# Turning a third of a graph's adjacency on TensorE instead of by DMA, in a four-layer graph network

### What is the reference?

```python
# layer 0
s = adj_f @ x[:, 0]; s = where(sum(adj, axis=1) > 0, s, 0)
y = relu(x @ w_self.T + s[:, None] * sum(w_neigh, axis=1)[None, :])
# layer 1 (graph attention, 4 heads), its projection and scores
h = (x @ W).reshape(N, 4, 128).transpose(1, 0, 2)
si, sj = einsum('hnd,d->hn', h, a[:128, 0]), einsum('hnd,d->hn', h, a[128:, 0])
# ... softmax over leaky_relu(si + sj) masked by adj, times h, elu
# layer 2: the same with 8 heads; layer 3: mean over neighbours and three matrices
```

### What does the change do?

The first 1024 columns of the adjacency (8 of 26 tiles) no longer go through the DMA transpose. Their bytes, with 64 added, are read as words of four bytes, TensorE turns them, and ScalarE copies them to `adjT` as 16-bit numbers and takes the 64 off again. These eight tiles lie in `adjT` as fours, the others as pairs, and readers go by `sources`. The parts of a row become 1024, 1152 and 1152 wide. The score weights stand between the two halves of the projection's weights, so that one set of matmuls of 264 and one of 256 columns gives both. The weights of layer 1 are loaded ahead of those of the neighbour term, and the score weights are computed ahead of the neighbour row. A load of weights for a later fold in layer 1's stage moves from tile T - 4 to T - 14.

```diff
-PARTS = [(0, 1112), (1112, 1112), (2224, 1104)]
+QUADS = 2
+QT = 4 * QUADS
+SHIFT = 64
+PARTS = [(0, QT * P), (QT * P, 1152), (QT * P + 1152, 1152)]
...
+def sources(adjT, j, lo, hi):
+    if j < QT:
+        return quads(adjT)[:, j // 4, lo:hi, j % 4]
+    return adjT[:, j // 2, lo:hi, j % 2]
...
 # SP: order of loads
             sp.dma_start(wself, matrix("L0_gnn_w_self")).then_inc(wself_in, 16)
+                sp.dma_start(acol, w["L1_gnn_a"].rearrange("(i p) b -> p (i b)", p=P)).then_inc(acol_in, 16)
+            for i in range(2):
+                sp.dma_start(w1[i], matrix("L1_gnn_W")[:, :, i * D // 2:(i + 1) * D // 2]).then_inc(w1_in, 16)
             sp.dma_start(wneigh, matrix("L0_gnn_w_neigh")).then_inc(wneigh_in, 16)
...
-                sp.dma_start_transpose(cols16[:, :, t * P:(t + 1) * P], rows8[b][:].bitcast(U16)).then_inc(cols_in[b], 16)
+                sp.dma_start_transpose(cols16[:, :, t * P:(t + 1) * P], rows8[b][:, QT * P:].bitcast(U16)).then_inc(cols_in[b], 16)
...
 # TensorE
-                for k in range(K):
-                    nc.tensor.matmul(p_h[:], x1T[:, k, :], w1[:, k, :], start=(k == 0), stop=(k == K - 1))
...
-                for k in range(K):
-                    last = nc.tensor.matmul(p_s[:, 0, :], x1T[:, k, :], w1a[:, k, :], start=(k == 0), stop=(k == K - 1))
-                last.then_inc(h_done, 1)
+                for half, lo, wide in ((p_h, 0, D // 2 + 2 * H), (p_h2, D // 2 + 2 * H, D // 2)):
+                    for k in range(K):
+                        last = nc.tensor.matmul(half[:, 0:wide], x1T[:, k, :], w1x[:, k, lo:lo + wide],
+                                                start=(k == 0), stop=(k == K - 1))
+                    last.then_inc(h_done, 1)
+
+            def turn_rows(t, b):
+                pe.wait_ge(conv_done, NPART * t + 1)
+                if t == 0:
+                    pe.wait_ge(nrow_ready, 1)
+                else:
+                    pe.wait_ge(turned_read, t)
+                for g in range(QUADS):
+                    last = nc.tensor.transpose(p_rho[:, g * P:(g + 1) * P],
+                                               rows8[b][:, g * 4 * P:(g + 1) * 4 * P].bitcast(F32), ident[:])
+                last.then_inc(turned_done, 1)
...
             project0(0)
+            attention_columns()
             neighbour_row()
             transpose0(1, 1)
-            attention_columns()
+            turn_rows(0, 0)
             for t in range(T):
                 transpose1(t, t % 2)
                 if exists(t + 1):
...
                 project1(t)
+                if exists(t + 1):
+                    turn_rows(t + 1, (t + 1) % 2)
...
 # ScalarE
-                nc.scalar.activation(rows8[b][:, lo:lo + width], rows[k], ACT.Copy,
+                nc.scalar.activation(rows8[b][:, lo:lo + width], rows[k], ACT.Copy, bias=float(SHIFT) if k == 0 else 0.0,
                                      accum_out=deg2[b][:, k:k + 1]).then_inc(conv_done, 1)
+
+            def turned_rows(t):
+                act.wait_ge(turned_done, t + 1)
+                nc.scalar.activation(quad16[:, :, 2 * t * P:2 * (t + 1) * P],
+                                     p_rho[:, 0:QUADS * P].bitcast(U16).rearrange("p (g c) -> p g c", g=QUADS),
+                                     ACT.Copy, bias=-float(SHIFT * 257)).then_inc(turned_read, 1)
...
-                nc.scalar.copy(scores[:, t, 0:2 * H], p_s[:, 0, :]).then_inc(score_done, 1)
-                nc.scalar.copy(h[:, t, :, 0:d], p_h[:].rearrange("p (h d) -> p h d", d=d)).then_inc(h_ready, 1)
+                nc.scalar.copy(scores[:, t, 0:2 * H], p_h[:, D // 2:D // 2 + 2 * H]).then_inc(score_done, 1)
+                for i, bank in enumerate((p_h, p_h2)):
+                    act.wait_ge(h_done, 2 * t + 1 + i)
+                    nc.scalar.copy(h[:, t, 2 * i:2 * i + 2, 0:d],
+                                   bank[:, 0:D // 2].rearrange("p (h d) -> p h d", d=d)).then_inc(h_ready, 1)
...
             for t in range(1, T):
                 root(t)
+                turned_rows(t)
                 if exists(t + 1):
                     convert(t + 1, (t + 1) % 2, 0)
                 projected(t - 1)
...
-            P2.sync(sp, fold, T - 4)
+            P2.sync(sp, fold, T - 14)
```

More of the change, by code:

```diff
@@ L76, in nodes, with quads @@
 def nodes(a, t, lo=0, hi=P):
-    n0 = 2 * P * (t // 2) + t % 2
-    return a[n0 + 2 * lo:min(n0 + 2 * hi - 1, N):2]
+    step = 4 if t < QT else 2
+    n0 = step * P * (t // step) + t % step
+    return a[n0 + step * lo:min(n0 + step * (hi - 1) + 1, N):step]
+def quads(adjT):
+    flat = adjT[:, 0:QT // 2, :, :].rearrange("p (g b) n c -> p g (b n c)", g=QUADS)
+    return flat.rearrange("p g (n q) -> p g n q", q=4)
+def sources(adjT, j, lo, hi):
+    if j < QT:
+        return quads(adjT)[:, j // 4, lo:hi, j % 4]
+    return adjT[:, j // 2, lo:hi, j % 2]
 def exists(t):
@@ L245, in tiled @@
             return ap.rearrange("p (k c) -> p k c", k=K)
-        rest = sb("rest", [P, 2 * PARTS[0][1] + NP])
+        rest = sb("rest", [P, PARTS[1][1] + PARTS[2][1] + NP])
         rows = [shared[:, 0:PARTS[0][1]].bitcast(I32), rest[:, 0:PARTS[1][1]].bitcast(I32),
                 rest[:, PARTS[1][1]:PARTS[1][1] + PARTS[2][1]].bitcast(I32)]
-        x0row = rest[:, 2 * PARTS[0][1]:2 * PARTS[0][1] + NP]
-        w0, w1 = sb("w0", [P, K, D]), sb("w1", [P, K, D])
-        w1a = sb("w1a", [P, K, 2 * H])
+        x0row = rest[:, PARTS[1][1] + PARTS[2][1]:]
+        w0, w1x = sb("w0", [P, K, D]), sb("w1", [P, K, D + 2 * H])
+        w1, w1a = [w1x[:, :, 0:D // 2], w1x[:, :, D // 2 + 2 * H:]], w1x[:, :, D // 2:D // 2 + 2 * H]
         nrow = shared[:, PARTS[0][1]:PARTS[0][1] + D]
@@ L260, in layer0_block @@
         s2 = [sb(f"s2_{i}", [P, NPART]) for i in range(2)]
-        deg2 = [sb(f"deg2_{i}", [P, NPART]) for i in range(2)]
+        deg2 = [sb(f"deg2_{i}", [P, NPART + 1]) for i in range(2)]
         s1 = sb("s1", [P, 1])
@@ L275, in layer0_block @@
         p_x, p_y, p_x1, p_h = pb("px", [P, D]), pb("py", [P, D]), pb("px1", [P, D]), pb("ph", [P, D])
-        p_s, p_rho = pb("ps", [P, K, 2 * H]), pb("prho", [P, D])
+        p_h2, p_rho = pb("ph2", [P, D]), pb("prho", [P, D])
+        p_w1a = p_h2[:, 0:K * 2 * H].rearrange("p (k c) -> p k c", k=K)
         p_w = [pb(f"pw{i}", [P, D]) for i in range(2)]
@@ L309, in layer0_block @@
         x1_t = scr["x1"].rearrange("(t p) c -> t p c", p=P)
-        cols16 = adjT[:].rearrange("p b i two -> p b (i two)").bitcast(U16)
+        cols16 = adjT[:, QT // 2:, :, :].rearrange("p b i two -> p b (i two)").bitcast(U16)
+        quad16 = quads(adjT).rearrange("p g n q -> p g (n q)").bitcast(U16)
+        turned_done, turned_read = sem("turned_done"), sem("turned_read")
         block = ctx.enter_context(nc.Block())
@@ L325, in _ @@
             sp.dma_start(wself, matrix("L0_gnn_w_self")).then_inc(wself_in, 16)
+            with nc.allow_non_contiguous_dma("the attention vector, laid over partitions"):
+                sp.dma_start(acol, w["L1_gnn_a"].rearrange("(i p) b -> p (i b)", p=P)).then_inc(acol_in, 16)
+            for i in range(2):
+                sp.dma_start(w1[i], matrix("L1_gnn_W")[:, :, i * D // 2:(i + 1) * D // 2]).then_inc(w1_in, 16)
             sp.dma_start(wneigh, matrix("L0_gnn_w_neigh")).then_inc(wneigh_in, 16)
@@ L356, in _ @@
                 load_rows(0, k)
-            with nc.allow_non_contiguous_dma("the attention vector, laid over partitions"):
-                sp.dma_start(acol, w["L1_gnn_a"].rearrange("(i p) b -> p (i b)", p=P)).then_inc(acol_in, 16)
-            sp.dma_start(w1[:], matrix("L1_gnn_W")).then_inc(w1_in, 16)
             features(1, 1)
@@ L394, in _ @@
             nc.gpsimd.memset(ones[:], 1.0).then_inc(consts, 1)
+            for b in range(2):
+                nc.gpsimd.memset(deg2[b][:, NPART:NPART + 1], -float(SHIFT * QT * P))
             nc.gpsimd.memset(rows[-1][:, PARTS[-1][1] - 1:PARTS[-1][1]], 0).then_inc(pads_zero, 1)
@@ L398, in late @@
                 if t == 4:
-                    pool.wait_ge(h_done, 1)
+                    pool.wait_ge(h_done, 2)
                 pool.wait_ge(x1_ready, t + 1)
@@ L438, in attention_columns @@
             def attention_columns():
-                pe.wait_ge(w1_in, 16)
+                pe.wait_ge(w1_in, 32)
                 for i in range(H):
@@ L445, in attention_columns @@
                     for k in range(K):
-                        last = nc.tensor.transpose(p_w[i % 2][:, k * P:(k + 1) * P], w1[:, k, i * P:(i + 1) * P], ident[:])
+                        last = nc.tensor.transpose(p_w[i % 2][:, k * P:(k + 1) * P], w1[i // 2][:, k, (i % 2) * P:(i % 2 + 1) * P],
+                                                   ident[:])
                     last.then_inc(w1T_done, 1)
@@ L451, in attention_columns @@
                     for i in range(H):
-                        last = nc.tensor.matmul(p_s[:, k, 2 * i:2 * i + 2], w1T[:, i, k * P:(k + 1) * P], acol,
```

(55 more changed lines are left out.)

### Where does the old version spend its time?

The page is one execution under the profiler, slowest core; times in us unless marked ns, Lnnn a source line. Parts: engine busy times, 40 slices in busy tenths (PEclk is TensorE's granted clock), DMA queues, the critical chain, the costliest instruction groups (busy, mean ns, idle before and its releaser), DMA issues. The chain is left out here.

```text
span 2452.3 us, 42941 instructions
## 1 busy us (share of the span) xinstructions
PE 2390.5 (97%) x18665; PEld 1467.6 (60%) x18665; DVE 1876.7 (77%) x2155; ACT 623.4 (25%) x1673; POOL 305.1 (12%) x286
## 2 busy tenths in 40 slices
PE   8999999999999999999999999999999998999998
PEld 5555599999999994433333333333333443588886
DVE  6888489999999999789999999999999711111222
ACT  4666510212222222070000000222210311233332
POOL 0000002334243433000000000000000210000000
PEclk9999999999999999999999999999999999999999
DMA  8999400111101113201001001111220442211121
GB/s 249 307 311 285 133 32 18 36 35 36 36 31 37 36 42 99 91 33 34 22 23 29 22 22 40 52 63 61 73 72 17 170 146 77 69 52 52 59 92 65
DMA packets 148271, 193.64 MB, mean 79 GB/s; under 512 B 83776, under 2 KB 85240, under 8 KB 147699
## 3 DMA queue, kind: packets, MB, share of 16 engines
q1 hardware_dynamic: 118099, 151.30, 20.4%
q10 hardware_dynamic: 25824, 25.96, 3.3%
q0 software_dynamic: 4160, 13.63, 1.5%
HBM read 131.65 MB, written 48.13 MB: 73 GB/s over the span
## 5 line engine op out<-in xcount | busy, mean ns | idle before, releaser
L1279 PE MATMUL a_acc<-a_wgt,hbuf 128*32 128x416 f32 x9984 | 873.8, 513 | 5.4 <-DVE a_wgt L1225 5.4
L1279 PEld LDWEIGHTS a_acc<-a_wgt,hbuf 128*32 128x32 f32 x9984 | 299.9, 110 | 579.4 <-issue 573.1
L1042 PE MATMUL a_acc<-hbuf,a_wgt 128*128 128x129 f32 x5408 | 617.7, 276 | 13.3 <-DVE a_wgt L1018 13.0
L1042 PEld LDWEIGHTS a_acc<-hbuf,a_wgt 128*128 128x128 f32 x5408 | 609.0, 192 | 22.6 <-DVE a_wgt L1018 22.6
L1018 DVE SCALAR_TENSOR_TENSOR a_wgt<-shared,f_qj,adjT 128x512 f32<-128x512 f32 (+1 forms) x728 | 587.0, 847 | 40.9 <-PE a_acc L1042 5.4
L1225 DVE SCALAR_TENSOR_TENSOR a_wgt<-shared,f_qj,adjT 128x1664 f32<-128x1664 f32 x208 | 400.3, 1945 | 17.4 <-PE a_acc L1279 1.5
L1225 DVE SCALAR_TENSOR_TENSOR a_wgt<-a_rho_b,f_qj,adjT 128x1664 f32<-128x1664 f32 x208 | 400.3, 1945 | 17.2 <-PE a_acc L1279 1.7
L1535 PE MATMUL l_acc<-l_parts,l_cols 128*128 128x512 f32 x1352 | 308.4, 390 | 4.1 <-ACT l_cols L1518 2.4
L1535 PEld LDWEIGHTS l_acc<-l_parts,l_cols 128*128 128x128 f32 x1352 | 253.2, 188 | 59.6 <-issue 4.0
L1568 DVE SCALAR_TENSOR_TENSOR l_zres<-l_acc,l_rdeg,l_zres 128x512 f32<-128x512 f32 x26 | 19.5, 751 | 218.6 <-PEq L1541 206.8
L1518 ACT CAST l_cols<-adjT 128x512 fp32r<-128x512 uint8 (+1 forms) x182 | 107.3, 591 | 201.3 <-PE l_acc L1535 200.3
(11 more groups left out here) (196 smaller groups left out, 1701.7 us busy)
## 6 DMA issues: line engine op xcount, KB each, us to landing
shared<-in_adj_dram SPq DMA_DIRECT2D x25, 556.0 KB
l_rest<-in_adj_dram SPq DMA_DIRECT2D x25, 556.0 KB
l_rest<-in_adj_dram SPq DMA_DIRECT2D x25, 551.5 KB
x<-l_x POOLq DMA_DIRECT2D x26, 256.0 KB, 4.5
a_xin<-x ACTq DMA_DIRECT2D x26, 256.0 KB, 2.6
x<-a_xin ACTq DMA_DIRECT2D x26, 256.0 KB, 2.0
p_xin<-x SPq DMA_DIRECT2D x26, 256.0 KB, 2.7
shared<-rho SPq DMA_DIRECT2D x8, 832.0 KB, 4.3
```

Of the source, the lines that this page charges most:

```text
L1042: last = nc.tensor.matmul(bank[m][:, (i - i0) * (d + 1):(i - i0 + 1) * (d + 1)], wgt[n % W][:, i * P:(i + 1) * P], h[:, j, head, :], start ...
L1279: last = nc.tensor.matmul(acc[u % 2][k][32 * g:32 * g + 32, :].rearrange("p (t c) -> p t c", c=32), weights[k], streams[:, :, 32 * g:32 * ...
```

### How long did it take before?

| what | value |
|---|---|
| profiled execution, its own time | 2454.22 us |
| its span in the trace | 2452.3 us |
| PE, PEld, DVE, ACT, POOL busy | 97%, 60%, 77%, 25%, 12% of the span |
| mean granted TensorE clock | 0.991 of full speed |
| PE MATMUL L471, L489 (projections, layer 0) | 97.6 and 93.7 us, 208 instructions each |
| PE MATMUL L495 (scores, layer 0) | 24.8 us, 208 instructions |
| ACT ACTIVATE L549 (conversions, three forms) | 30.2, 29.9 and 29.0 us |
| transfers of the whole launch | 193.64 MB, mean 79 GB/s |

### Did it help?

Run time went up by 0.62%.

The changed kernel takes 2468.26 us (median of four runs, 2466.89 to 2468.68), against 2453.81 us for the kernel before in the same comparison. The ratio is 1.0062, with a 95% interval of 1.005 to 1.0074: slower by 0.6%.

A forecast was written before the change was run, and what follows sets the result against it. In layer 0, a loop through ScalarE and VectorE was held as long as busy TensorE's work, with the copy lengthening it. Tiles +12.5 and start -1.5 were summed to +11: 2465 us, range 2446 to 2473.

The forecast's parts named there:

- +12.5 us for the tiles: Layer 0, from the second tile on: some 23 tiles, each 0.55 us longer, give +12.5 us.
- -1.5 us at the start: Start of layer 0: of VectorE's 8.39 us lost to the second tile's product, a net 1.5 us is won back.
- The tile isn't bound by TensorE or by transfers alone; a loop over ScalarE and VectorE is as long.: Layer 0's tiles: besides busy TensorE, a second loop through ScalarE and VectorE has the same length, 8.59 us a tile.
- The fewer transposed bytes save nothing.: Layer 0's tiles: fewer bytes through the DMA transpose gain no time, since hardly any instruction waits for rows.
- The copy lengthens the loop: 8.95 us for a tile.: Layer 0, ScalarE's loop: 8.59 less 0.24 of waiting, plus 0.60 of added copying, gives 8.95 us a tile.
- Copying the projection in halves: Layer 0, ScalarE's loop: copying the projection in two halves adds about 0.12 us a tile.
- The copy also waits for the turned words, in a loop over two tiles of 18.3 us.: Layer 0: the copy waits for words TensorE turns behind the previous tile's projection; 18.3 us for two tiles, 9.15 each.
- that row and the megabyte of weights: Start of layer 0: 1 MB of weights goes ahead and the neighbour row stands behind, within the -1.5 us.

### Why was the prediction right or wrong?

The main cause of the slowdown is where ScalarE's copy of the turned words stands. Ahead of the first conversion it lengthens a closed loop of ScalarE and VectorE, and it waits there for words that TensorE turns late; each tile of layer 0 takes 9.02 us in place of 8.59. With this one line moved behind the tile's last conversion the tile took 8.36 us and the kernel 2452.46 us, level with the kernel before in the same comparison (2452.60); the change as made took 2468.26 us, 14.45 above the kernel before in its own.

The prediction was 2465 us, made of +12.5 us for the tiles and -1.5 us at the start. The mechanism in the tiles held, with sizes somewhat off; the gain at the start did not come, and one cost was not counted.

- *The tile isn't bound by TensorE or by transfers alone; a loop over ScalarE and VectorE is as long.* It held, but for 0.23 us. With the score matmuls merged and the copy out of the way the tile stopped at 8.36 us, against 8.59 with TensorE full. This is VectorE's own chain, with 0.27 us for the root from ScalarE: when the turning was taken out as well, TensorE stood 0.35 us a tile for VectorE's rows, and the tile was still 8.36 us.
- *The fewer transposed bytes save nothing.* It held. With all of the adjacency turned by DMA again, and the copy's place no longer in question, the tile was 8.36 us with or without the turning, and the kernel took 2448.4 us with it and 2447.9 without. So the turning itself gained nothing: the little that is left over the kernel before, ratios of 0.9993 with it and 0.9986 without, does not need it.
- *The copy lengthens the loop: 8.95 us for a tile.* The mechanism held, the size was 0.10 too high. With the copy in the loop but with nothing to wait for, the tile was 8.85 us, 0.49 of it the copy. Copying the projection in halves, put at 0.12 us, took 0.52 us from its start to the next, against 0.48 in one piece.
- *The copy also waits for the turned words, in a loop over two tiles of 18.3 us.* It held, at 18.04 us. The tiles' term was mis-sized for that reason: 9.02 us and not 9.15, so +9.5 us from the second tile to the end of layer 0 where +12.5 was forecast.
- *The start gives 1.5 us back.* Wrong. The second tile came 0.65 us later. VectorE's wait of 8.39 us for that tile's product fell to 1.36, but the first tile came 7.68 us later, with 5.77 us of VectorE's waiting for the neighbour row behind the attention columns. The prediction had named that row and the megabyte of weights, and set the row's price too low. The weights behind that megabyte held VectorE for 1.71 us, but ahead of its wait for the row, so this cost nothing more. This step is read from the two traces; no run put the start back by itself.
- *Not counted: the load of weights for a later fold, moved to an earlier tile of layer 2's projection.* It was part of the change and had no term in the sum. SP waits for layer 1's last tile with the next features behind it, TensorE stands 6.94 us where it stood 2.90, and the stretch is 4.88 us longer. With the load put back alone the kernel was 3.4 us faster, and beside the moved copy 3.7 us.

So the total came close partly because errors cancelled: 3.0 us too much for the tiles, 2.2 too little at the start and 4.9 left out.

The copy's price can be read against a rule. The Trainium skill, "ScalarE: Activation LUTs", section "What ACT_TABLE_LOAD costs", gives an ACTIVATE with immediate scale and bias 186 ns and 0.833 ns for each column, less about 93 ns between neighbours. By that page an estimate for 512 columns is 0.61 us alone and 0.52 in a row; the traces roughly agree, with 0.60 and 0.49 us.

The Trainium skill, "Perfetto Trace Analysis", section "Optimization Strategies" under "Optimizing DMA Performance", says to optimize the engines that block the critical path when the matmul engine idles for others. The traces agree: TensorE waited 0.7 to 0.8 us a tile for the rows, and one copy moved in another engine's queue, with no work removed, gave 15.8 us between the two medians.

### What carries over to other kernels?

When one engine is full, look for loops through other engines that are just as long: follow the last wait from a tile to the next, and price what the change puts inside it, not what it takes off the full engine. New work in an ordered queue belongs where that queue waits anyway; behind the last instruction that another engine needs, the same copy cost nothing here (8.36 us a tile with it and without it). A load moved earlier in a queue of transfers takes its waits with it, and everything behind it stands too.

### What did the runs show that was not expected?

A DMA share of 1.04 to 1.10 with 299 to 314 GB/s stood beside tiles in which nothing waited for rows: a full share was no sign of a limit here. The stall of 6.94 us in layer 2's projection cost more than itself. TensorE's granted clock had been at full speed (2.4 GHz) until 976 us; over the end of the stall and the first matmuls behind it, from 976 to 982 us, its mean was 0.61 of that, so it stood in part at its lower level (1.2 GHz). The eight matmuls behind the stall took 5.59 us where the later ones took 3.60. A stall of 2.90 us had such a price too: in the kernel before, the eight behind it took 4.74 us. The list of waits puts only 1.0 us down to the copy's wait for TensorE from 60 to 240 us. By the spacing of the instructions it is 0.17 us in each tile, some 3.4 us in the 20 tiles there: waits this short show in the distance from start to start, not in the list.
